# Layer-1 cross attention: GpSimd adds all four probability tiles of a step, TensorE sums one tile per pair of heads

### What is the reference?

```python
q = _ln((x @ Wq + bq).reshape(b, s1, H, HD), qn_w, qn_b)
kv = jnp.concatenate([y_main @ Wk + bk, y_main @ Wv + bv], axis=-1).reshape(b, s2, H, 2 * HD)
k, v = _ln(kv[..., :HD], kn_w, kn_b), kv[..., HD:]
s = jnp.einsum('bhqd,bhkd->bhqk', q, k) * SCALE
p = jax.nn.softmax(s, axis=-1)       # the sum over the keys is what the change touches
ctx = jnp.einsum('bhqk,bhkd->bhqd', p, v)
```

### Which lines change?

GpSimd first adds tiles 0 and 1 for each pair of heads, as before, and then adds tile 2 and tile 3 onto the same result, in place: six adds a step in place of four. TensorE then has one tile per pair of heads, and so four sum products in place of eight. In the last chunk of each group nothing changes. The buffer of the results shrinks from eight to four tiles, and ScalarE's wait for a free slot counts the adds tile by tile.

```diff
--- before.py
+++ after.py
@@ -1324,10 +1324,10 @@
     SHIFTED = STACK + 2
     order = Cross1Order()
     N, STEPS, LAG = order.chunks, order.steps, order.score_lag
-    STACKS, VALUES, SUMS = SPAN + 2, SPAN + 3, 8
+    STACKS, VALUES, SUMS = SPAN + 2, SPAN + 3, 4
     PER = NCH // SPAN
     HALVES = [2 if m % NCH < NCH - 1 else 1 for m in range(N)]
-    ADDED = [2 * sum(HALVES[:m]) for m in range(N + 1)]
+    ADDED = [sum(6 if half == 2 else 2 for half in HALVES[:m]) for m in range(N + 1)]
     with ExitStack() as ctx:
         t = Tiles(nc, ctx, "cross1", c["finished"])
         w_raw = t.sb("w_raw", [P, CC, GW])
@@ -1450,13 +1450,21 @@
             nc.gpsimd.memset(stacks[STACK:SHIFTED, :, :, :].bitcast(F32), 1.0).then_inc(prepared, 1)
             pool.wait_ge(prepared, 1)
 
-            def add_halves(m, half):
+            def add_first(m):
+                at_least(pool, sums_used, m - 1)
                 for pair in range(2):
-                    first = 8 * m + 4 * half + pair
+                    first = 8 * m + pair
                     pool.wait_ge(exp_done, first + 3)
-                    at_least(pool, sums_used, m - 1)
-                    nc.gpsimd.tensor_tensor(halves[:, (4 * m + 2 * half + pair) % SUMS, :],
+                    nc.gpsimd.tensor_tensor(halves[:, (2 * m + pair) % SUMS, :],
                                             probs[:, first % SLOTS, :], probs[:, (first + 2) % SLOTS, :],
+                                            ALU.add).then_inc(halves_done, 1)
+
+            def add_tile(m, b):
+                for pair in range(2):
+                    n, total_so_far = 8 * m + 2 * b + pair, halves[:, (2 * m + pair) % SUMS, :]
+                    pool.wait_ge(exp_done, n + 1)
+                    pool.wait_ge(halves_done, ADDED[m] + 2 * (b - 2) + pair + 1)
+                    nc.gpsimd.tensor_tensor(total_so_far, total_so_far, probs[:, n % SLOTS, :],
                                             ALU.add).then_inc(halves_done, 1)
 
             for n in range(STEPS + 1):
@@ -1466,7 +1474,7 @@
                     nc.gpsimd.tensor_tensor(k_lo[:, (n - 1) % 2, :], k_lo[:, (n - 1) % 2, :], k_hi[:, (n - 1) % 2, :],
                                             ALU.subtract).then_inc(klo_done, 1)
                 if 0 <= m < N:
-                    add_halves(m, 0)
+                    add_first(m)
                 if u > 0 and (n - 2 * SPAN - 1) % SPAN == 0 and u < N // SPAN and u % PER > 0:
                     pool.wait_ge(factor_done, u - u // PER)
                     pool.wait_ge(total_done, u)
@@ -1474,7 +1482,8 @@
                                             factor[:, u % 2, :].unsqueeze(1).to_broadcast([P, 2, S]),
                                             ALU.mult).then_inc(total_scaled, 1)
                 if 0 <= m < N and HALVES[m] == 2:
-                    add_halves(m, 1)
+                    add_tile(m, 2)
+                    add_tile(m, 3)
 
         @block.tensor
         def _(pe):
@@ -1580,10 +1589,9 @@
                     return nc.tensor.matmul(ps[j * HD:(j + 1) * HD, OUT + u % 2, S:2 * S], c["ones"][rows, 0:HD],
                                             source[rows, j % 2 * S:(j % 2 + 1) * S], start=start, stop=stop)
 
-                for half in range(HALVES[m]):
-                    for j in range(HG):
-                        last = add(j, slice(0, P), halves[:, (4 * m + 2 * half + j // 2) % SUMS, :],
-                                   first_of_span(m) and half == 0, last_of_span(m) and half == 1)
+                for j in range(HG):
+                    last = add(j, slice(0, P), halves[:, (2 * m + j // 2) % SUMS, :],
+                               first_of_span(m), last_of_span(m) and HALVES[m] == 2)
                 for b in range(2 * HALVES[m], TPC):
                     for j in range(HG):
                         last = add(j, slice(0, min(P, width(m) - b * P)), probs[:, (8 * m + 2 * b + j // 2) % SLOTS, :],
@@ -1641,9 +1649,11 @@
                 if n >= SLOTS:
                     old = n - SLOTS
                     act.wait_ge(v_used, old // 2 + 1)
-                    act.wait_ge(halves_done, ADDED[old // 8] + min(4, 2 * HALVES[old // 8]))
-                    if HALVES[old // 8] == 1 and old % 8 >= 4:
+                    b, pair = divmod(old % 8, 2)
+                    if HALVES[old // 8] == 1 and b >= 2:
                         act.wait_ge(sums_used, old // 8 + 1)
+                    else:
+                        act.wait_ge(halves_done, ADDED[old // 8] + 2 * max(0, b - 1) + pair + 1)
                 nc.scalar.activation(probs[:, n % SLOTS, :], ps[:, SCORE + n % 2, :], ACT.Exp,
                                      scale=SCALE1).then_inc(exp_done, 1)
```

### What does the profiler show before the change?

The page is one execution under the profiler, slowest core; times in us unless marked ns, Lnnn a source line. Parts: engine busy times, 40 slices in busy tenths (PEclk is TensorE's granted clock), DMA queues, the critical chain, the costliest instruction groups (busy, mean ns, idle before and its releaser), DMA issues. The chain is left out here.

```text
span 1978.5 us, 32373 instructions
## 1 busy us (share of the span) xinstructions
PE 1729.8 (87%) x10528; PEld 1346.9 (68%) x10530; DVE 1120.1 (57%) x2630; ACT 1113.8 (56%) x2300; POOL 285.8 (14%) x203
## 2 busy tenths in 40 slices
PE   7689999999999999999989997478989899885554
PEld 6478888888888888888848554267767677543322
DVE  3456665556666655566414213656777766437966
ACT  5367777777777777777603210035656565517622
POOL 2000000000000000000000000114445454501900
PEclk9799999999999999999999988689999999985567
DMA  7000000000000000000250221122222222630000
GB/s 268 3 6 7 3 5 5 5 3 5 5 5 3 5 5 5 3 5 4 88 204 20 107 96 49 32 71 60 68 61 71 55 64 61 224 113 1 1 1 11
DMA packets 53762, 89.41 MB, mean 45 GB/s; under 512 B 9489, under 2 KB 19225, under 8 KB 52514
## 3 DMA queue, kind: packets, MB, share of 16 engines
q1 hardware_dynamic: 53666, 88.17, 14.3%
HBM read 60.88 MB, written 0.52 MB: 31 GB/s over the span
## 5 line engine op out<-in xcount | busy, mean ns | idle before, releaser
L488 PE MATMUL cross_pc_ps<-layer_ctx_hl,cross_pt_hi 128*128 128x512 f32 x1024 | 371.4, 402 | 1.9 <-DVE cross_pt_lo L640 1.8
L640 DVE TENSOR_TENSOR cross_pt_lo<-cross_t_ps,cross_pt_hi 128x512 fp32r<-128x512 f32 x256 | 165.6, 687 | 333.3 <-ACT cross_pt_hi L583 333.3
L490 PE MATMUL cross_pc_ps<-layer_ctx_hl,cross_pt_lo 128*128 128x256 f32 x1024 | 287.0, 280 | 0.0
L1772 DVE TENSOR_REDUCE cross_chunk_max<-cross_ps 128x1 f32<-128x512 f32 (+1 forms) x256 | 172.8, 687 | 97.2 <-PE cross_ps L1521 95.2
L488 PEld LDWEIGHTS cross_pc_ps<-layer_ctx_hl,cross_pt_hi 128*128 128x128 f32 x1024 | 192.4, 188 | 47.8 <-ACT cross_pt_hi L583 2.5
L490 PEld LDWEIGHTS cross_pc_ps<-layer_ctx_hl,cross_pt_lo 128*128 128x128 f32 x1024 | 193.3, 189 | 3.7
L1647 ACT ACTIVATE layer1cross_probs<-cross_ps 128x512 f32<-128x512 f32 x256 | 145.9, 596 | 70.5 <-PE cross_ps L1551 63.5
L571 ACT ACTIVATE cross_probs<-cross_probs,cross_negmax 128x512 f32<-128x512 f32 x256 | 183.6, 731 | 2.3 <-DVE cross_negmax L662 2.3
L651 DVE CUSTOM_DVE_ANT_0 cross_probs<-cross_s_ps,cross_rrms 128x512 f32<-128x512 f32 x256 | 166.0, 684 | 18.0 <-PE cross_s_ps L468 9.5
L550 ACT ACTIVATE cross_sq_hi<-cross_k_ps 128x512 fp32r<-128x512 f32 x128 | 76.7, 599 | 171.6 <-PE cross_k_ps L447 171.6
L1458 POOL TENSOR_TENSOR cross_halves<-layer1cross_probs 128x512 f32<-128x512 f32 x120 | 152.7, 1299 | 13.9 <-ACT layer1cross_probs L1647 13.9
(11 more groups left out here) (362 smaller groups left out, 3659.1 us busy)
## 6 DMA issues: line engine op xcount, KB each, us to landing
cross_stacks<-cross_k_hi SPq DMA_DIRECT2D x256, 64.0 KB, 2.0
cross_stacks<-cross_k_lo SPq DMA_DIRECT2D x128, 64.0 KB, 2.0
queries_wq<-in_wq SPq DMA_DIRECT2D x4, 1024.0 KB, 8.8
queries_raw<-in_ctxT SPq DMA_DIRECT2D x4, 1024.0 KB, 7.9
queries_raw<-in_ctx SPq DMA_DIRECT2D x4, 1024.0 KB, 5.4
layer_rows_w<-in_wo SPq DMA_DIRECT2D x4, 1024.0 KB, 8.0
layer_wide_w<-in_wq_s SPq DMA_DIRECT2D x4, 1024.0 KB, 13.1
layer_rows_w<-in_wo_s SPq DMA_DIRECT2D x1, 4096.0 KB
```

The costliest lines, as they stand in the source:

```text
L488: nc.tensor.matmul(pc_ps[:, q, :], pt_hi[:, q, cols], ctx_hl[:, tile, :], start=(tile == 0), stop=False)
L490: last = nc.tensor.matmul(pc_ps[:, q, 0:CD], pt_lo[:, q, cols], ctx_hl[:, tile, 0:CD], start=False, stop=(tile == NT - 1))
L640: nc.vector.tensor_tensor(pt_lo[:, q, :], t_ps[:, q, :], pt_hi[:, q, :].bitcast(F32), ALU.subtract).then_inc(ptlo_done, 1)
L1772: nc.vector.tensor_reduce(chunk_max[:, k, p % SPAN:p % SPAN + 1], ps[:, ring_bank("max", p, k), 0:width(p)], AX_X, ALU.max)\
```

### How fast was the old version?

| | |
|---|---|
| median of 3 runs | 1979.38 us (1978.18 to 1980.81) |
| the profiled execution | 1980.2 us, its span 1978.5 us |
| PE busy over the span | 1729.8 us (87%) |
| DVE, ACT busy | 1120.1 us (57%), 1113.8 us (56%) |
| POOL (GpSimd) busy | 285.8 us (14%) |
| L1458, the GpSimd adds | 120 of them, 152.7 us, 1299 ns each |

### What happened to the run time?

New time over old: 1.0126, so slower.

The changed kernel takes 2004.99 us (2002.46 to 2006.24) where the kernel before takes 1980.1 us: a ratio of 1.0126, 95% interval 1.011 to 1.0142. It is 25 us slower, where 1972 us was predicted.

A forecast was written before the change was run, and what follows sets the result against it. The prediction took TensorE to set the pace in the changed stage, at about 11.4 us a step. Of 14.6 us of work saved it counted 12 x 0.52 + 4 x 0.3 = 7.4 us, giving 1972 us, between 1965 and 1979.

The forecast's parts named there:

- GpSimd "has room": GpSimd in a changed-stage step: with 56 more adds, 71 us in all, its work is 10.2 us of 11.4 at most.
- about 11 of 15 closing steps waited for VectorE: Steps closing a span: at the turning of the shifts TensorE already waits there for VectorE, about 1 us each.
- TensorE sets the pace, and the sums are shorter: Changed stage: VectorE and ScalarE mostly wait for TensorE; halving 1.05 us of sums in 28 chunks takes off about 14.6 us.
- The 7.4 us on the path: TensorE's gain in the stage: 0.52 us for 12 chunks, about 0.3 us for four closing steps, nothing for eleven.
- the prediction's own rule: Sums in steps between closing ones count in full, 0.52 us; closing steps already waiting for VectorE count nothing.
- "Shorter sums only lengthen that wait": About 11 of 15 closing steps: TensorE waits for VectorE before turning the shifts, so shorter sums there gain nothing.
- The way to lose that it named: GpSimd, busy up to 90% of a step, delivers low keys late, holding the maxima products: 0.5 us in 28 steps, about 1990 us.

### Why was the prediction wrong?

**The main cause.** Every second step closes a span of two chunks of keys; in such a closing step VectorE makes the new softmax shifts by a chain of short operations, and TensorE waits for them. GpSimd's two more adds a step make its adds run on through this chain, and a short VectorE operation with a cast or with two inputs in SBUF then lasts about as long as a GpSimd add. The cast was held so before (1.20 us beside 0.17, in 8 of 16 closing steps, now in 9). New are the difference that completes the shifts, 1.18 us in place of 0.17 in 8 of 16 closing steps, and the change of the shifts, 1.55 us in place of 0.42 in 8 of 12. TensorE's waits for the shifts and for the copies behind them rose from 19.2 to 41.6 us; with the shorter sums but only four adds they were 24.0. The mean granted clock of the stage fell from 0.96 to 0.91 with it, and the products other than the sums took 14.3 us more. With GpSimd made to begin these adds only after the shifts, and all else as changed, the kernel took 1957.7 us in place of 2005.0; with the adds left where they are and VectorE's chain rewritten as reductions, which took 0.15 to 0.17 us each and 0.42 us for the change, it took 1976.9.

**GpSimd "has room": right, but the wrong question, and the step that failed.** The prediction summed GpSimd's work to at most 10.2 of the 11.4 us of a step, and GpSimd did keep up; it still waited 188 us in the stage for the low keys. But it set the 71 us of new adds only against GpSimd's own time, asked only when GpSimd's results are ready, and put at nothing, without a reason, what the adds do to VectorE while they run. The runs showed 27 us there: with four sum products the kernel took 2005.0 us with six adds and 1978.3 with four. Where the adds lie in time matters, since they hold another engine. The sign was in the trace before: the cast of 8 numbers a lane took 0.17 us in 8 closing steps and 1.20 us in the other 8, and the prediction noted that about 11 of 15 closing steps waited for VectorE without asking why such short operations were late.

**TensorE sets the pace, and the sums are shorter: right, a little over-sized.** The prediction took 14.6 us of work off TensorE, by halving the 1.05 us of a step's sums. The trace shows 12.1 us off (35.0 to 22.9), since four products still take 0.61 us.

**The 7.4 us on the path: close to one measurement by luck.** The prediction counted nothing in eleven closing steps, as TensorE waits there for the shifts anyway. With GpSimd standing back in both, the kernel with four sum products took 1957.7 us and that with eight 1965.0, so 7.3 us. But these kernels wait for the shifts in only 5 and 3 closing steps, so that by the prediction's own rule the sums of 23 or more steps would count in full, some 10 us at the 0.44 us measured, and the stage did get 10.3 us shorter; the whole times, on two chips, leave the gain anywhere from 1 to 15 us. In the kernel that the 7.4 us were meant for, with its holds and its four adds, the shorter sums brought 3 us.

**"Shorter sums only lengthen that wait", at no cost: wrong in the cost.** With four sum products and only four adds the wait for the shifts did lengthen, from 10.3 to 14.7 us. But the kernel took 1978.3 us, 3 us less than the kernel before beside it (1981.2) in place of 7: the mean granted clock of the stage was 0.94 in place of 0.96, and the products other than the sums took 4.4 us more.

**The way to lose that it named** was GpSimd falling behind, about 1990 us (1979 and 28 steps of 0.5 us make 1993). The loss was of another kind and larger. With the sum products doubled again, so that only the six adds were left of the change, the kernel took 2011.7 us.

**All six kernels together** (eight or four sum products; medians, and in brackets the stage in the profiled execution):

| GpSimd's adds | eight products | four products |
|---|---|---|
| four a step | 1980.1 us (459.0) | 1978.3 us (456.8) |
| six a step | 2011.7 us (489.1) | 2005.0 us (482.3) |
| none beside the shifts, four or six a step | 1965.0 us (445.0) | 1957.7 us (434.7) |

Down the columns the two more adds cost 27 to 32 us, and the holds that were there before some 15 to 21; across, the sum products are worth 2 to 7 us, in the stage 2 to 10, most where nothing is held. (The kernels were not all timed together: the kernel before took 1980.1 us beside the changed one, 1981.2 and 1982.0 beside the others. The run with four adds and four products left one tile out of the sums, and the run with six adds and eight products doubled them; the last row has four adds with eight products and six with four.)

### What carries over to other kernels?

Before work is put on an idle GpSimd, look at which VectorE operations run at the same time: short casts and two-input operations in SBUF that other engines wait for should not lie beside it. Here 71 us of work on a GpSimd that kept up cost 27 us of time. One line whose duration jumps between two values over its repetitions (0.17 and 1.20 us) is the sign; a wait that lets GpSimd begin a little later can cost nothing and give back far more than the work that was saved (47 us here). And a wait of an engine that sets the pace isn't free even where the work is off the path, if its clock falls in the rest.

### What did the runs show of the hardware?

- The hold lasts to the end of a GpSimd instruction, and it repeats: with four GpSimd adds back to back (4.95 us), three VectorE operations in a row each lasted about one add or longer (1.19, 1.18, 1.55 us). GpSimd wasn't visibly slower for it: the adds of tiles 2 and 3 took 1298 ns on average in the changed kernel and 1286 where GpSimd stands back.
- A reduction does the work of a cast from SBUF to SBUF unheld: 0.16 us for 128x8 in the midst of GpSimd's adds, where the cast took 1.19 us; the reduction over 128x256 took 0.42 us, where the difference of two tiles took 1.55 us.
- TensorE's waits can cost clock too: in one closing step of the changed kernel, with a wait of 2.26 us, its granted clock fell to 0.50 (1.2 GHz) and came back to 1.00 after nearly 7 us, while in the same step of the kernel before, with a wait of 0.80 us, it stayed at 1.00. The Trainium skill's page "TensorE: Matmul & The Clock Gate", section "What's actually happening", says that the throttled state is the default and activity lifts it; the trace agrees with the fall to 0.50 behind the wait, and with the return to 0.98 from 1389 us on, once TensorE was busy again.
